# An attention and mixture-of-experts kernel: expert tiles of the first six groups start before the routing of the last group

### What is the reference?

```python
def reference(x, adj, W, a, gate_w, gate_b, w1, w2, w3):
    # graph attention, for each batch
    h = layernorm(x)
    Wh = h @ W
    e = leaky_relu((Wh @ a[:128])[:, :, None] + (Wh @ a[128:])[:, None, :], 0.2)
    x = x + elu(softmax(where(adj > 0, e, -9e15), axis=2) @ Wh)
    # experts
    h = layernorm(x)
    probs = softmax(h @ gate_w + gate_b)
    top_probs, top_idx = top_k(probs, 2)
    top_probs = top_probs / sum(top_probs)
    dispatch = sum(one_hot(top_idx, 16) * top_probs[..., None], axis=-2)
    hidden = silu(h @ w1[e]) * (h @ w2[e])        # for every expert e
    return x + sum over e of (hidden @ w3[e]) * dispatch[..., e]
```

### Which lines change?

- The tiles 0 to 32 get a table of their own (`early_e`, `early_r`), worked out in iteration 16 from the counts of the groups 0 to 5. The tiles from 33 on still use the table made of all counts.
- Iteration 18 is gone. Its stages for the last group (second copy, transpose, logits, choices, ranks, positions, rest) and the steps of the final table stand between the steps -2 to 11 of the tile pipeline. The loads of rows begin when the early table and the last `wh` are there.
- The rings of rows and results have 28 places instead of 16; the added ones lie over `h`, `hT`, `mask` and `wh` of the first phase.
- There are 143 tiles instead of 144.
- The gates come from one tanh on ScalarE at step 80 and two VectorE operations at step 82, in place of exp, add, reciprocal and product ahead of the tiles.
- The split of expert weights runs one iteration earlier; the steps at which chunks of results are loaded and added are set anew, and each load waits for the results that it reads.

```diff
-    U = 16
-    TILES = -(-(K * TOKENS // P + E - 1) // U) * U
+    U = 28
+    U_OWN = 16
+    TILES = K * TOKENS // P + E - 1
...
-    RES_AT = (78, 78, 78, 110, 118, 126, 142, TILES)
-    ADD_AT = (86, 94, 102, 114, 122, 134, TILES + 3, TILES + 3)
+    GATES_AT = 80
+    RES_AT = (90, 90, 90, 106, 122, 138, TILES, TILES)
+    ADD_AT = (86, 94, 102, 110, 118, 130, TILES + 3, TILES + 3)
...
-            for it in range(-2, GROUPS + 3):
+            for it in range(-2, GROUPS + 2):
                 body(it, it % 2)
...
-        def table_at(table, n):
+        def table_at(early, table, n):
+            if n < EARLY_TILES:
+                return early[n:n + 1, 0:1]
             return table[n % P:n % P + 1, n // P:n // P + 1]
...
             def load_rows(n):
                 trip, j = divmod(n, U)
-                first = sp.value_load(table_at(table_r, n), min_val=0, max_val=E * REGION)
+                if n == EARLY_TILES:
+                    sp.wait_ge(table_done, 1)
+                first = sp.value_load(table_at(early_r, table_r, n), min_val=0, max_val=E * REGION)
...
             def load_results(c):
+                wait_results(min(last_tile_of(max(c, EARLY)), TILES - 1))
...
-            sp.wait_ge(table_done, 1)
+            sp.wait_ge(early_done, 1)
+            sp.wait_ge(wh_done, GROUPS)
             for n in range(TILES):
                 load_rows(n)
                 if n == U - 1:
                     fill_up(sp, 0, E // 2)
                     fill_up(sp, E // 2, E)
...
             iterations(body)
-            rest_of_group(GROUPS - 1)
-            pe.wait_ge(table_done, 1)
+            pe.wait_ge(early_done, 1)
             pe.wait_ge(w12_lo_done, E)
             pe.wait_ge(w3_in, 16 * E)
...
-            tiles(tile)
+            tile(-2)
+            tile(-1)
+            normalised_transposed(GROUPS - 1)
+            tile(0)
+            logits(GROUPS - 1)
+            rest_of_group(GROUPS - 2)
+            tile(1)
+            ranks(GROUPS - 1)
+            tile(2)
+            rest_of_group(GROUPS - 1)
+            tiles(tile, 3)
...
-            act.wait_ge(gap_done, GROUPS)
-            nc.scalar.activation(exp_gap[:, :], gap[:, :], ACT.Exp).then_inc(gap_exp, 1)
             nc.scalar.preload_act_table_set("silu_and_others")
...
+                if step == GATES_AT:
+                    act.wait_ge(gap_done, GROUPS)
+                    nc.scalar.activation(tanh_gap[:, :], gap[:, :], ACT.Tanh, scale=0.5).then_inc(gap_tanh, 1)
...
-            tiles(tile)
+            tile(-2)
+            tile(-1)
+            copy_transposed(GROUPS - 1)
+            tiles(tile, 0)
...
+            def full_tiles():
+                nc.vector.tensor_tensor(full_i[:, :], upto[:, 0, :], region_no[:, :], ALU.subtract).then_inc(early_step, 1)
+                dve.wait_ge(early_step, 1)
+                nc.vector.tensor_scalar(full_i[:, :], full_i[:, :], 7, None, ALU.arith_shift_right).then_inc(early_step, 1)
...
+                nc.vector.scalar_tensor_tensor(early_r[:, :], n_skip[:, :], float(P), over_row[:, :], ALU.mult, ALU.add)\
+                    .then_inc(early_done, 1)
...
             def body(it, s):
+                early = it == GROUPS
...
-            tiles(tile)
+            tile(-2)
+            tile(-1)
+            second_copy(GROUPS - 1)
+            tile(0)
+            choices(GROUPS - 1)
+            tile(1)
+            positions(GROUPS - 1)
+            tile(2)
+            counts_final()
+            tile(3)
+            tile_counts()
...
+            tile(11)
+            rows_of_tiles()
+            tiles(tile, 12)
```

More of the change, by code:

```diff
@@ L62, in gnn_moe_kernel @@
     RES = 3
-    RES_AT = (78, 78, 78, 110, 118, 126, 142, TILES)
-    ADD_AT = (86, 94, 102, 114, 122, 134, TILES + 3, TILES + 3)
+    GATES_AT = 80
+    RES_AT = (90, 90, 90, 106, 122, 138, TILES, TILES)
+    ADD_AT = (86, 94, 102, 110, 118, 130, TILES + 3, TILES + 3)
     def last_tile_of(chunk):
         return -(-(chunk + 1) * C * P * K // P) + E - 2
-    for c in range(CHUNKS - 1):
-        assert RES_AT[c] - U >= last_tile_of(max(c, EARLY))
-        assert ADD_AT[c] >= RES_AT[c] - U + 8
+    for c in range(CHUNKS):
+        assert RES_AT[c] - U < ADD_AT[c]
         if c >= RES:
-            assert RES_AT[c] - U >= ADD_AT[c - RES] + C - 1
+            assert ADD_AT[c - RES] + C <= ADD_AT[c]
     W3_BEHIND = 3
@@ L132, in gnn_moe_kernel @@
         shift = sb("shift", [P, 2 * Q], F32)
-        h = sb("h", [P, Q * D], F32)
-        hT = sb("hT", [P, Q * N], F32)
-        wh = sb("wh", [P, 2, Q * D], F32)
+        spare = sb("spare", [P, (U - U_OWN) * (ROW + D)], F32)
+        h = spare[:, 0:Q * D]
+        hT = spare[:, Q * D:Q * (D + N)]
+        mask = spare[:, Q * (D + N):Q * (D + 2 * N)].bitcast(BF16).rearrange("p (s n) -> p s n", s=2)
+        wh_at = (U - U_OWN) * ROW
+        assert wh_at >= Q * (D + 2 * N) and wh_at + 2 * Q * D <= (U - U_OWN) * (ROW + D)
+        wh = spare[:, wh_at:wh_at + 2 * Q * D].rearrange("p (s n) -> p s n", s=2)
+        rows_spare = spare[:, 0:(U - U_OWN) * ROW].rearrange("p (u r) -> p u r", r=ROW)
+        y_spare = spare[:, wh_at:(U - U_OWN) * (ROW + D)].rearrange("p (u r) -> p u r", r=D)
         work = sb("work", [P, 12 * Q * N], F32)
@@ L181, in gnn_moe_kernel @@
         table_r = sb("table_r", [P, 2], I32)
-        rows = sb("rows", [P, U, ROW], F32)
+        full_i = sb("full_i", [P, E], I32)
+        full = sb("full", [P, E], F32)
+        full_end = sb("full_end", [P, E], F32)
+        over = sb("over", [P, E], F32)
+        over_full = sb("over_full", [P, E], F32)
+        n_over = sb("n_over", [P, 1], F32)
+        n_skip = sb("n_skip", [P, 1], F32)
+        over_row = sb("over_row", [P, 1], F32)
+        early_e = sb("early_e", [P, 1], I32)
+        early_r = sb("early_r", [P, 1], I32)
+        rows = sb("rows", [P, U_OWN, ROW], F32)
         xT_hi = sb("xT_hi", [P, 2, P], F32R)
@@ L197, in gnn_moe_kernel @@
         adj_in = [sem(f"adj_in{i}") for i in range(A)]
-        w12_in = [sem(f"w12_in{e}") for e in range(E)]
+        w12_in = [sem(f"w12_in{i}") for i in range(E // 2)]
         w3_in = sem("w3_in")
@@ L289, in iterations, with tiles, rows_at, y_at @@
         def iterations(body):
-            for it in range(-2, GROUPS + 3):
+            for it in range(-2, GROUPS + 2):
                 body(it, it % 2)
-        def tiles(body):
-            for n in range(-2, TILES + W3_BEHIND):
+        def tiles(body, first):
+            for n in range(first, TILES + W3_BEHIND):
                 body(n)
-        def table_at(table, n):
+        def rows_at(n, first, last):
+            j = n % U
+            return rows[:, j, first:last] if j < U_OWN else rows_spare[:, j - U_OWN, first:last]
+        def y_at(n):
+            j = n % U
+            return y[:, j, :] if j < U_OWN else y_spare[:, j - U_OWN, :]
+        def table_at(early, table, n):
+            if n < EARLY_TILES:
+                return early[n:n + 1, 0:1]
             return table[n % P:n % P + 1, n // P:n // P + 1]
@@ L378, in load_rows @@
                 wait(sp, y_out[j], trip * 16)
-                sp.dma_start(rows[:, j, :], rows_dram[bass.ds(first, P), :]).then_inc(rows_in[j], 16)
+                sp.dma_start(rows_at(n, 0, ROW), rows_dram[bass.ds(first, P), :]).then_inc(rows_in[j], 16)
             def wait_scattered(groups):
@@ L386, in _, with wait_results @@
             res_v = result_dram.rearrange("(k n b) d -> n k b d", k=K, n=N)
+            def wait_results(last):
+                for j in range(U):
+                    wait(sp, y_out[j], ((last - j) // U + 1) * 16)
             def load_results(c):
+                wait_results(min(last_tile_of(max(c, EARLY)), TILES - 1))
                 wait(sp, sum_done, c - RES + 1)
@@ L399, in _ @@
                     fill_up(sp, E // 2, E)
-                for c in range(CHUNKS - 1):
+                for c in range(CHUNKS):
                     if RES_AT[c] == n:
                         load_results(c)
-            for s in y_out:
-                sp.wait_ge(s, 16 * TRIPS)
-            load_results(CHUNKS - 1)
+            for c in range(CHUNKS):
+                if RES_AT[c] >= TILES:
+                    load_results(c)
             sp.wait_ge(out_done, 16 * CHUNKS)
@@ L447, in _ @@
                     out=result_dram, out_offset=bass.IndirectOffsetOnAxis(
[L448 to L449 removed]
+                        ap=rows_at(n, D, D + 1).bitcast(U32), axis=0),
+                    in_=y_at(n), in_offset=None, bounds_check=NOWHERE - 1, oob_is_err=False,
                 ).then_inc(y_out[n % U], 16)
@@ L456, in _ @@
             pe.wait_ge(gnn_in, 32)
-            nc.tensor.transpose(hT_ps[:, 0:P], gw[:, :], ident[:, :]).then_inc(gwT_done, 1)
-            pe.wait_ge(gwT_copied, 1)
+            nc.tensor.transpose(hT_ps[:, 0:P], gw[:, :], ident[:, :]).then_inc(wa_step, 1)
+            pe.wait_ge(wa_copied, 1)
             pe.wait_ge(a_spread, 1)
```

(155 more changed lines are left out.)

161 lines of the change are left out of this document (80 added, 81 removed).

### What did one profiled run look like?

The page is one execution under the profiler, slowest core; times in us unless marked ns, Lnnn a source line. Parts: engine busy times, 40 slices in busy tenths (PEclk is TensorE's granted clock), DMA queues, the critical chain, the costliest instruction groups (busy, mean ns, idle before and its releaser), DMA issues.

```text
span 431.5 us, 10756 instructions
## 1 busy us (share of the span) xinstructions
PE 355.3 (82%) x2345; PEld 303.5 (70%) x2358; DVE 309.2 (72%) x1419; ACT 280.7 (65%) x891; POOL 273.4 (63%) x287
## 2 busy tenths in 40 slices
PE   1777888887888865449789999999999999999930
PEld 1565776765776754338578888888888888888820
DVE  4667989999999888536536666666667776775744
ACT  2478999999999964215435555555556777777720
POOL 1000677777777777777777777666666666577650
PEclk9997899899899885559969999999999999999985
DMA  7653344565611111134533343333943467755334
GB/s 205 182 157 87 123 132 147 159 185 164 195 50 52 52 55 46 56 88 121 153 105 100 103 112 101 88 91 89 363 116 94 123 208 222 226 134 136 124 100 145
DMA packets 68997, 55.99 MB, mean 130 GB/s; under 512 B 9246, under 2 KB 62758, under 8 KB 68936
## 3 DMA queue, kind: packets, MB, share of 16 engines
q1 hardware_dynamic: 51912, 34.04, 28.3%
q0 software_dynamic: 8704, 17.06, 11.7%
q10 hardware_dynamic: 8320, 4.19, 3.4%
HBM read 32.88 MB, written 23.43 MB: 130 GB/s over the span
## 4 chain that ended last, share of the span: by engine, by line
PE 54%; DVE 7%; issue 4%; POOL 4%; DMA 3%; ACT 3%; POOLq 0%; SPq 0%; DVEq 0%; ACTq 0%
PE bank L601 24%; PE bank L585 15%; PE bank L592 7%; PE bank L578 4%; POOL dispatched_rows L435 4%; PE bank L488 2%; DMA expert_results<-y,rows 1%; DVE top_i L835 1%; DVE x_all L961 1%; ACT work L629 1%; DMA rows<-dispatched_rows 1%; PE bank L528 1%; DMA work<-expert_results 1%; ACT pay L682 1%; DVE x_stats L805 1%
## 5 line engine op out<-in xcount | busy, mean ns | idle before, releaser
L446 POOL DMA_INDIRECT expert_results<-y,rows x144 | 141.9, 985 | 62.6 <-issue 55.6
L435 POOL DMA_INDIRECT dispatched_rows<-pay,pos x128 | 129.4, 1011 | 80.4 <-DVE pos L895 41.7
L601 PE MATMUL bank<-w_split,xT_hi 128*128 x288 | 128.2, 446 | 0.0
L971 DVE TENSOR_TENSOR hid<-silu,bank 128x256 f32<-128x256 f32 x144 | 60.6, 421 | 68.7 <-ACT silu L703 67.8
L703 ACT ACTIVATE silu<-bank 128x256 f32<-128x256 f32 x144 | 55.2, 383 | 77.1 <-PE bank L601 77.1
L585 PE MATMUL bank<-w3s,hidT 128*128 x576 | 89.1, 278 | 0.0
L585 PEld LDWEIGHTS bank<-w3s,hidT 128*128 128x128 f32 x576 | 76.4, 193 | 13.4 <-issue 0.4
L601 PEld LDWEIGHTS bank<-w_split,xT_hi 128*128 128x128 f32 x288 | 55.9, 194 | 6.8
L601 PE MATMUL bank<-w_split,xT_lo 128*128 x144 | 58.2, 404 | 0.0
L592 PE MATMUL bank<-ident,hid 128*128 128x128 f32 x288 | 56.0, 277 | 0.0
L578 PE MATMUL bank<-ident,rows 128*128 128x128 f32 x144 | 40.3, 280 | 13.8 <-DMA rows<-dispatched_rows 13.8
(11 more groups left out here) (127 smaller groups left out, 589.3 us busy)
## 6 DMA issues: line engine op xcount, KB each, us to landing
rows<-dispatched_rows SPq DMA_DIRECT2D x144, 66.0 KB, 1.9
work<-expert_results SPq DMA_DIRECT2D x16, 512.0 KB, 4.9
x_all<-in_x SPq DMA_DIRECT2D x16, 256.0 KB, 3.4
work<-in_adj SPq DMA_DIRECT2D x16, 256.0 KB, 3.1
w_split<-in_L_ffn_w SPq DMA_DIRECT2D x32, 128.0 KB, 3.3
out<-x_all ACTq DMA_DIRECT2D x8, 512.0 KB
expert_results<-y,rows POOLq DMA_INDIRECT x144, 2.5
w3s<-in_L_ffn_w SPq DMA_DIRECT2D x16, 128.0 KB
```

What stands on the lines that cost most here:

```text
L435: nc.gpsimd.indirect_dma_start(out=rows_dram, out_offset=bass.IndirectOffsetOnAxis(ap=pos[:, slot, k, q:q + 1].bitcast(U32), axis=0), in_= ...
L446: nc.gpsimd.indirect_dma_start(out=result_dram, out_offset=bass.IndirectOffsetOnAxis(ap=rows[:, n % U, D:D + 1].bitcast(U32), axis=0), in_ ...
L601: last = nc.tensor.matmul(mlp_ps[n % 2][:, :], rows_part[:, n % 2, :], w[:, w_part:w_part + 2 * H], start=(k == 0), stop=(k == 2))
L971: nc.vector.tensor_tensor(hid[:, n % 2, :], silu[:, n % 2, :], mlp_ps[n % 2][:, H:2 * H], ALU.mult)\
```

### What were the times without the change?

| | |
|---|---|
| median of 3 runs | 430.53 us (429.73 to 430.95) |
| profiled execution | 433.22 us, span 431.5 us |
| TensorE matmul busy | 355.3 us, 82% |
| VectorE busy | 309.2 us, 72% |
| ScalarE busy | 280.7 us, 65% |
| GpSimd busy | 273.4 us, 63% |
| mean granted TensorE clock | 0.905 of full speed |

### What was predicted before the run?

TensorE was to end about 18 us sooner, but GpSimd's scatters of results to bind at the end, gaining 17 to 18 us less a little for uneven issue; 430.5 less about 16.5 gave 414 us, range 409 to 421.

### Did it help?

Change in run time: -3.6%.

The changed kernel takes 415.24 us (median of 4 runs, 414.1 to 417.78) against 430.74 us before (4 runs, 429.73 to 433.04): ratio 0.9638, 95% interval 0.9603 to 0.9672, or 15.5 us less. The profiled execution took 417.78 us with a span of 416.0 us. The times and ratios in this document leave out one slow execution, of 436.77 us at a granted clock of 0.909, among six of the kernel with short rings and the old steps of the chunks.

A forecast was written before the change was run, and what follows sets the result against it.

The forecast's parts named there:

- The early start less what the last group's stages cost back: TensorE's tile 0 begins at about 172 us instead of 188.5; stages between tile steps cost perhaps 5 of 16 back, leaving 11 to 12.
- One tile less: In TensorE's tile phase, 143 tiles instead of 144 give 1.5 us.
- The ring takes away most of 4.8 us: 28 places remove most of TensorE's 4.8 us wait for rows, whose places came free late while GpSimd scattered groups.
- GpSimd binds at the end: GpSimd, unmoved, reaches the first tile at about 214 us; 143 results at 1.28 us last until about 398 instead of 416.
- 0.30 us between two issues: On GpSimd, scatters of 0.99 us each plus about 0.30 us of issue between two make 1.28 us a tile.
- The tail: Behind GpSimd's last scatter, the remaining time stays at 15.5 us.
- The strongest way to the other side: Last group's chain and tile steps block each other, TensorE at half clock for ten tiles: 433 us; slower given 0.04.

### Why was the prediction right, and where its sum was off?

**The main cause.** The kernel is 15.5 us faster because TensorE begins the tiles 16.4 us earlier (first transpose at 172.1 us instead of 188.5) *and* the rings are long enough to carry it until GpSimd is free. GpSimd scatters the groups' rows first and comes to the first tile's result at 213.1 us before and 212.5 us after the change; only then does the first place come free. Each part was tried alone, with the steps of the chunks or of the first store chosen so that no slow issue or late load stood in the way:

| | start as before | early start |
|---|---|---|
| ring of 16 | 1 (kernel before, 430.7 to 431.9 us) | 0.993 (0.990 to 0.996), 429.3 us |
| ring of 28 | 0.981 (0.978 to 0.984), 423.8 us | 0.952 (0.950 to 0.954), 411.1 us |

The single gains are 2.5 and 8.0 us, 10.5 together; both give 20.7. With the short ring TensorE waited 14 to 15.6 us for tile 16, nearly all that it had won. The two parts are not additive, because one moves TensorE against a time on GpSimd that the change does not set, and the other decides how far it may run ahead. The cells differ in more than their names. The three new ones have 143 tiles and the change's other edits (gates by tanh, earlier split of weights), the kernel before has 144; so one tile, 1.48 us, is in each gain. The cell of the early start alone has the old steps for loading and adding the chunks, and both cells of the long ring have the first chunk's store four steps later than the changed kernel, which took 415.2 us. In the traces of these three GpSimd was at the first result by 209.8 to 210.1 us, some 3 us before the kernel before, so up to that much of each gain may be the first phase's; the other edits were not run by themselves. Neither can explain why both parts together give 10 us more than the sum of the single gains.

**The early start less what the last group's stages cost back: right.** The forecast gave 16 us less 5, so 11 to 12. Compared at the product of tile 3, where the full clock has just come, TensorE is at 184.05 us instead of 195.82: 11.8 us. Traces of kernels that are alike up to there differ by 2 to 3 us at this point, so the agreement with 11 to 12 is no finer than that. With the last group's stages all ahead of the tiles the kernel took 417.6 us, ratio 0.966 against the change's 0.964: most of this gain comes from the small table and the early loads, and what placing the stages among the tile steps adds (2 us by two traces) is not told apart from nothing by the timing.

**One tile less: right**, 1.48 us.

**"The ring takes away most of 4.8 us": the wait is gone, but the net term was mis-sized.** Before, TensorE lost 7.5 us against its pace between tile 3 and the end (214.3 us for 140 tiles of 1.477 us), the wait of 4.8 us and the lower clock behind it, which the forecast left out. In the changed kernel the ring takes all of this away, but TensorE loses 5.4 us (210.7 us for 139 tiles) at another place, and that loss stood nowhere in the forecast: the new steps put the first chunk's store right behind the two loads of the fourth chunk's results. The issue of that store took 4.36 us on ScalarE's in-order queue instead of 0.38, TensorE stood for 2.8 us, and the granted clock was 0.58 in the 4 us after. With that store alone moved four steps later the issue took 0.42 us, TensorE's loss was 0.1 us and the kernel took 411.1 us, ratio 0.952: the collision costs about 5 us. So this term was 2.1 us instead of 4.8 and TensorE ended 15.35 us sooner (11.8, 1.5 and 2.1), not 18.

The Trainium skill, "DMA: Bandwidth & Descriptors", section "Issuing engines are not separate DMA queues", says that DMAs begun by ScalarE, SyncE and GpSimd run on the same 16 DMA engines and interleave, and that the sequencer's time to initiate one is usually small beside the DMA itself. The trace fits the first (DMA share 0.91 to 0.93 while the store was issued) and shows an exception to the second, 4.36 us of issue for 512 KB, where the loads of 512 KB took 3.8 us (median) from issue to landing. The trace speaks against that lock as the whole cause: inside ScalarE's record of 4.36 us SyncE began four loads of rows, 1.1 to 1.3 us apart, each with an issue of 0.34 to 0.35 us as elsewhere, so SyncE held the generator for at most 1.4 us of it and did not wait long for it. Whether full DMA engines or ScalarE's own queue held the store's issue was not separated here.

**"GpSimd binds at the end": not in the changed kernel.** The forecast took GpSimd to start on results at 214 us and to end at 398, at 1.28 us for each. It started at 212.5 and its last issue was at 400.9: at about 376 us it had caught up with the delayed TensorE, and from there on it waited 0.50 us between results instead of 0.30. The total of 414 us was close in part by luck. The forecast had GpSimd as the limit at the end and no collision; in fact the collision held TensorE back, and GpSimd followed it with the same 15.35 us. Without the collision the kernel took 411.1 us, 3 us below the forecast. There the claim came true: GpSimd runs without a longer gap to the end, 1.30 us for each result (184.3 us for 142), and its last issue begins 5.6 us behind TensorE's last product instead of 4.3. By that trace a TensorE that is faster still would give little unless GpSimd's 271 indirect DMAs begin sooner or become fewer. (The forecast's 0.30 us between two issues cannot be read from the group it named, where 54.7 us for 140 give 0.39; it is the gap of the single scatters while GpSimd is behind.)

**The tail: right**, 15.1 us from GpSimd's last issue, 15.25 before. **The strongest way to the other side** (stages and tiles block each other at half clock for ten tiles, 433 us) did not come: the full clock was there from tile 3 on, and the full pace from tile 4.

### What carries over to other kernels?

When a stage is to begin earlier, look for the in-order engine that serves it and is busy until a fixed time, and ask how many places its ring has until then; the start and the ring have to be changed together. Transfers whose steps are set anew should be checked against each other: a large store issued on a computing engine right behind large loads can hold that engine (4.4 us here). Where two limits lie within a few microseconds, a sum right in total may have both terms wrong, so read the gaps of each engine at the end.

### What was not expected of the hardware?

- The issue of a 512 KB store on ScalarE's queue took 3.89 to 4.36 us in the three kernels that issued it less than 2 us after SyncE had issued two 512 KB loads of results, and 0.38 to 0.49 us everywhere else.
- In one kernel with the short ring a load of 66 KB of rows took 9.13 us behind six loads of 512 KB; the median in the changed kernel is 1.8 us.
- GpSimd's arrival at the first result differs by over 2 us between the changed kernel and its variants (209.8 to 212.5 us), though the run with only the first store moved has no edit before 300 us. The difference grows in the first phase: from 40 to 75 us the granted clock was 0.90 in the traces that arrived at 212.4 us or later, and 0.95 to 1.00 in the others. Why it differed is not shown.
